# Eight-core decoder kernel: the order of the first loads, and how the last tile is finished and stored

## The diff under test

At the start the packed first weights are issued first, then the 64 KB of turned x that hold batch 0, then the identity, then the other three batches of turned x. The wait ahead of the first projection covers the first two; the identity has a semaphore of its own, waited for before the first transpose with it, and the other batches have one, waited for before batch 1 is projected.

At the end, for the last expert of the last tile of layer 1, y of the second batch goes to a bank of its own (bank 0) and `values` signals after each batch. `finish` takes the place of `add_expert` and `normalise`: it sums batch 0 and makes its statistics, then does the same with batch 1, and then normalises one after the other; GpSimd makes the inverse deviation of each batch by itself, and each batch is stored by itself (64 KB).

```diff
@@ -496,12 +496,14 @@
     tail = Tail(core, st, "rope", bank_t, bias[:, :], None, lambda b: (core.s_x, 16 * X_LOADS))
     core.take_banks(0, bank0=(s_shift, G * NB), bank1=(s_shift, G * NB), bank2=(s_pT, G * NB), bank3=(s_raw, NB),
                     bank4=(s_mov[0], 2 * NB), bank5=(s_mov[1], NB), bank6=(s_cTm, NB), bank7=(tail.x_moved, NB))
-    FIRST_LOADS = 3
+    FIRST_LOADS = 2
+    s_ident, s_xT = sem("identity_loaded"), sem("other_xT_loaded")
 
     def load(sp):
-        sp.dma_start(core.xT_all[:, :], dram["xT"]).then_inc(s_w, 16)
         sp.dma_start(first[:, :], dram["a0_first"]).then_inc(s_w, 16)
-        sp.dma_start(core.ident[:, :], dram["identity"]).then_inc(s_w, 16)
+        sp.dma_start(core.xT_all[:, 0:S], dram["xT"][:, 0:S]).then_inc(s_w, 16)
+        sp.dma_start(core.ident[:, :], dram["identity"]).then_inc(s_ident, 16)
+        sp.dma_start(core.xT_all[:, S:NB * S], dram["xT"][:, S:NB * S]).then_inc(s_xT, 16)
 
     def load_rest(sp):
         sp.dma_start(core.x_all[:, :], dram["x"]).then_inc(core.s_x, 16)
@@ -513,11 +515,13 @@
 
                 if b > 0:
                     pe.wait_ge(s_mov[0], 2 * b)
+                    pe.wait_ge(s_xT, 16)
                 pe.matmul(bank_j[0][:, 0:192], core.xT_all[:, b * S:(b + 1) * S], wqkv[:, :],
                           start=True, stop=True).then_inc(s_prj[0], 1)
             if part == 2:
 
                 pe.wait_ge(s_pad, b + 1)
+                pe.wait_ge(s_ident, 16)
                 if b > 0:
                     pe.wait_ge(s_mov[1], b)
                 for r in range(4):
@@ -1320,6 +1324,11 @@
         self.s_rs = sem("rstd_ready")
         self.s_xn = sem("xn_ready")
 
+        self.s_fin = sem("last_sum_step")
+        self.s_feps = sem("last_eps_added")
+        self.s_frs = sem("last_rstd_ready")
+        self.s_fxn = sem("last_xn_ready")
+
     def load_small(self, sp):
         for layer in range(2):
             sp.dma_start(self.b1[:, layer, :, :].rearrange("p e c -> p (e c)"), self.core.dram[f"f{layer}_b1"])\
@@ -1402,6 +1411,12 @@
 
                 return bank_h[1][:, 0:TB]
             return core.bank[at_y[i % len(at_y)]][:, (i % 2) * TB:(i % 2 + 1) * TB]
+
+        def y_of(i, t):
+            if t == HB - 1 and i == 2 * STEPS - 1:
+
+                return bank_h[0][:, 0:D]
+            return y_half(i)[:, t * D:(t + 1) * D]
 
         def tensor(pe):
             def hidden(tile, e, i):
@@ -1435,9 +1450,10 @@
                     pe.wait_ge(self.s_acc, i + 1 - len(at_y))
                 for t in range(HB):
                     for c in range(FC):
-                        mm = pe.matmul(y_half(i)[:, t * D:(t + 1) * D], self.hid[:, i % 2, c, t * S:(t + 1) * S],
+                        mm = pe.matmul(y_of(i, t), self.hid[:, i % 2, c, t * S:(t + 1) * S],
                                        self.w2[:, e, c, :], start=(c == 0), stop=(c == FC - 1))
-                mm.then_inc(self.s_y, 1)
+                    if t == HB - 1 or top2 and i % STEPS == STEPS - 1:
+                        mm.then_inc(self.s_y, 1)
 
             def quarter(k, g):
                 tile, e, i = step_of(k, g)
@@ -1589,6 +1605,27 @@
                                                  op0=ALU.mult, op1=ALU.add)
                 ins.then_inc(self.s_acc, 1)
 
+            def finish(i):
+
+                tile = i // E
+                add_bias(tile, i % E)
+                v.wait_ge(self.s_bias, i + 1)
+                for t in range(HB):
+                    at = self.acc[:, tile % 2, t, :]
+                    v.wait_ge(self.s_y, i + 1 + t)
+                    v.scalar_tensor_tensor(out=at, in0=y_of(i, t),
+                                           scalar=self.gates[:, tile % 2, t, i % E:i % E + 1], in1=at,
+                                           op0=ALU.mult, op1=ALU.add).then_inc(self.s_fin, 1)
+                    v.wait_ge(self.s_fin, 3 * t + 1)
+                    v.bn_stats(self.stats[:, t, :], at).then_inc(self.s_fin, 1)
+                    core.wait_apart(v, self.s_fin, 3 * t + 2)
+                    v.bn_aggr(self.mv[:, t, :], self.stats[:, t, :]).then_inc(self.s_fin, 1)
+                for t in range(HB):
+                    v.wait_ge(self.s_frs, t + 1)
+                    v.tensor_scalar(tokens(core.x_all, tile)[:, t * D:(t + 1) * D], self.acc[:, tile % 2, t, :],
+                                    self.mv[:, t, 0:1], self.rstd[:, t:t + 1], ALU.subtract, ALU.mult)\
+                        .then_inc(self.s_fxn, 1)
+
             def normalise(tile):
                 v.wait_ge(self.s_acc, E * (tile + 1))
                 for t in range(HB):
@@ -1624,7 +1661,9 @@
                 if e == 0 and not first:
                     choose(tile, 1)
                     normalise(tile - 1)
-                if last:
+                if last and top2:
+                    finish(i)
+                elif last:
                     add_expert(i)
                     normalise(tile)
                 elif e == E - 1:
@@ -1640,14 +1679,25 @@
                 pool.tensor_tensor(self.rstd[:, :], self.vpe[:, :], core.half_power[:, :], ALU.pow)\
                     .then_inc(self.s_rs, 1)
 
+            def last_inverse_deviation(t):
+                pool.wait_ge(self.s_fin, 3 * t + 3)
+                pool.tensor_tensor(self.vpe[:, t:t + 1], self.mv[:, t, 1:2], core.eps_tile[:, 0:1], ALU.add)\
+                    .then_inc(self.s_feps, 1)
+                pool.wait_ge(self.s_feps, t + 1)
+                pool.tensor_tensor(self.rstd[:, t:t + 1], self.vpe[:, t:t + 1], core.half_power[:, 0:1], ALU.pow)\
+                    .then_inc(self.s_frs, 1)
+
             def quarter(k, g):
                 tile, e, i = step_of(k, g)
                 if k == -1:
                     return
                 if e == 0 and i % STEPS > 0:
                     inverse_deviation(tile - 1)
-                if i % STEPS == STEPS - 1:
+                if i % STEPS == STEPS - 1 and not top2:
                     inverse_deviation(tile)
+                elif i % STEPS == STEPS - 1:
+                    for t in range(HB):
+                        last_inverse_deviation(t)
             return quarter
 
         return Phase(tensor, scalar, vector, gpsimd)
@@ -2236,12 +2286,15 @@
                 cross1.load_feats(sp, 2)
                 experts.load_w2(sp, 1)
                 cross1.load_feats(sp, 3)
-                for h in range(HALVES):
-                    sp.wait_ge(experts.s_xn, HALVES + h + 1)
-                    sp.dma_start(out[h * HB:(h + 1) * HB, :, :].rearrange("b p n -> p b n"),
-                                 core.x_all[:, h * TB:(h + 1) * TB].rearrange("p (b n) -> p b n", b=HB))\
-                        .then_inc(core.stored, 16)
-                sp.wait_ge(core.stored, 16 * HALVES)
+                sp.wait_ge(experts.s_xn, 2 * HALVES - 1)
+                sp.dma_start(out[0:NB - HB, :, :].rearrange("b p n -> p b n"),
+                             core.x_all[:, 0:(NB - HB) * D].rearrange("p (b n) -> p b n", b=NB - HB))\
+                    .then_inc(core.stored, 16)
+                for t in range(HB):
+                    b = NB - HB + t
+                    sp.wait_ge(experts.s_fxn, t + 1)
+                    sp.dma_start(out[b, :, :], core.x_all[:, b * D:(b + 1) * D]).then_inc(core.stored, 16)
+                sp.wait_ge(core.stored, 16 * (1 + HB))
 
             @block.tensor
             def _(pe):
```

## The computation

```python
def _layernorm(x, axis=-1, eps=1e-05):
    m = jnp.mean(x, axis=axis, keepdims=True)
    v = jnp.var(x, axis=axis, keepdims=True)
    return (x - m) / jnp.sqrt(v + eps)
...
    # x: (32, 128, 128) f32
    x = _layernorm(x + _L0_attn_ref(x, ...))      # first: 16 heads of 8, grouped, rotary positions
    x = _layernorm(x + _L0_xattn_ref(x, ctx_1024, ctx_1024, ...))
    x = _layernorm(x + _L0_ffn_ref(x, ...))       # 8 experts, top 1, gelu
    x = _layernorm(x + _L1_attn_ref(x, ...))
    x = _layernorm(x + _L1_xattn_ref(x, ctx_1024, ctx_1024, fside_BxSx4_0, ...))
    x = _layernorm(x + _L1_ffn_ref(x, ...))       # 8 experts, top 2, relu, 128 -> 512 -> 128
...
            logits = jnp.einsum('bsd,de->bse', x, router_w) + router_b
            ...
            gating = jax.nn.softmax(sparse_logits, axis=-1)
            h = jax.nn.relu(jnp.einsum('td,edh->eth', xf, w1) + b1[:, None, :])
            y = jnp.einsum('eth,ehd->etd', h, w2) + b2[:, None, :]
            out = jnp.einsum('etd,te->td', y, gf)
```

## The kernel as it stood

| | |
|---|---|
| time, median of 3 runs | 395.93 us |
| the profiled execution's own time | 395.95 us |
| span of its slowest core, core 4 | 394.2 us |
| spans of the 8 cores | 389.4 to 394.2 us |
| busy, of the span: PE / DVE / ACT / POOL | 91% / 70% / 53% / 12% |
| chain that ended last: PE / DVE / ACT / DMA / POOL | 66% / 22% / 5% / 1% / 1% |
| granted clock, in 40 slices | 9 tenths or more in all but 4 |

### Profiler output for the unedited kernel

One profiled execution on the slowest core, in us unless ns is written; L12 is line 12 of the kernel. 1 busy time (PEld: TensorE's weight loads), 2 busy tenths in 40 slices (PEclk: granted clock), 3 DMA queues, 4 the chain that ended last, 5 costly groups with the idle time before them and its releaser, 6 DMA issues.

```text
span 394.2 us, 9226 instructions; the slowest of 8 cores (389.4 to 394.2 us)
## 1 busy us (share of the span) xinstructions
PE 358.5 (91%) x3611; PEld 305.0 (77%) x3611; DVE 275.2 (70%) x745; ACT 209.0 (53%) x560; POOL 48.8 (12%) x99
## 2 busy tenths in 40 slices
PE   6889989989789998999999999989998977999994
PEld 2345676777679897988798979787887777999994
DVE  3679659878655578947898999458677688345633
ACT  1477565575775355557923416354656464534441
POOL 0000121100000300202105222011102030000000
PEclk9999999999999999999969987999999999999998
DMA  7999600011400100000352000005710000000000
GB/s 196 299 241 310 228 2 2 0 15 23 160 2 2 54 2 1 2 2 2 153 150 77 3 3 2 0 3 98 171 55 0 2 3 0 2 2 0 16 2 13
DMA packets 20795, 22.62 MB, mean 57 GB/s; under 512 B 3216, under 2 KB 15760, under 8 KB 20752
## 3 DMA queue, kind: packets, MB, share of 16 engines
q1 hardware_dynamic: 20752, 22.03, 19.2%
HBM read 19.66 MB, written 2.36 MB: 56 GB/s over the span
## 4 chain that ended last, share of the span: by engine, by line
PE 66%; DVE 22%; ACT 5%; issue 4%; DMA 1%; POOL 1%; SPq 0%; POOLq 0%; DVEq 0%; ACTq 0%
PE bank L1438 12%; PE bank L899 6%; PE bank L1422 5%; PE bank L939 4%; ACT probs_mem L1216 3%; PE bank L918 3%; PE bank L964 3%; PE bank L1822 3%; PE bank L1805 3%; PE bank L902 3%; PE bank L975 2%; PE bank L949 2%; PE bank L1425 2%; PE bank L537 2%; PE bank L1426 2%
## 5 line engine op out<-in xcount | busy, mean ns | idle before, releaser
L1496 ACT ACTIVATE experts_hidden<-bank,experts_b 128x256 f32<-128x256 f32 x128 | 51.6, 473 | 33.5 <-PE bank L1427 18.8
L1438 PE MATMUL bank<-experts_w,experts_hidden 128*128 128x128 f32 x512 | 62.0, 275 | 0.0
L1438 PEld LDWEIGHTS bank<-experts_w,experts_hidden 128*128 128x128 f32 x512 | 60.6, 192 | 1.2 <-ACT experts_hidden L1496 0.4
L1587 DVE SCALAR_TENSOR_TENSOR experts_acc<-bank,experts_gates,experts_acc 128x128 f32<-128x128 f32 x64 | 19.7, 347 | 40.8 <-PE bank L1438 39.8
L1202 ACT ACTIVATE ctx_mem<-bank 128x512 f32<-128x512 f32 x32 | 19.3, 603 | 33.5 <-PE bank L949 33.5
L1422 PE MATMUL bank<-xT_all,experts_w 128*128 128x256 f32 x128 | 30.6, 382 | 0.0
L1422 PEld LDWEIGHTS bank<-xT_all,experts_w 128*128 128x128 f32 x128 | 23.2, 190 | 3.8 <-issue 0.6
L1214 ACT ACTIVATE probs_mem<-bank,cross_top 128x128 f32<-128x128 f32 x64 | 18.5, 393 | 12.2 <-DVE cross_top L1082 12.2
L1216 ACT ACTIVATE probs_mem<-bank,cross_top 128x128 f32<-128x128 f32 x64 | 22.7, 383 | 3.5 <-DVE cross_top L1082 3.5
L1082 DVE TENSOR_REDUCE cross_top<-bank 128x4 f32<-128x512 f32 x32 | 20.5, 683 | 5.3 <-PE bank L918 5.3
L1094 DVE TENSOR_TENSOR probs_mem<-probs_mem,cross_inv 128x512 f32<-128x512 f32 x32 | 22.2, 694 | 1.1
(11 more groups left out here) (245 smaller groups left out, 793.4 us busy)
## 6 DMA issues: line engine op xcount, KB each, us to landing
experts_w<-in_f_w SPq DMA_DIRECT2D x8, 512.0 KB, 8.4
experts_w<-in_f_w SPq DMA_DIRECT2D x16, 256.0 KB, 5.9
box_features<-geo_mem SPq DMA_DIRECT2D x2, 1024.0 KB, 5.7
cross_feats<-box_features SPq DMA_DIRECT2D x16, 128.0 KB, 3.2
experts_b<-in_f_b SPq DMA_DIRECT2D x2, 512.0 KB, 5.7
att_wq<-in_x_wq SPq DMA_DIRECT2D x1, 512.0 KB, 8.3
att_wk<-in_x_wk SPq DMA_DIRECT2D x1, 512.0 KB, 9.0
att_wv<-in_x_wv SPq DMA_DIRECT2D x1, 512.0 KB, 10.1
```

The source lines that it names most:

```text
L1438: mm = pe.matmul(y_half(i)[:, t * D:(t + 1) * D], self.hid[:, i % 2, c, t * S:(t + 1) * S], self.w2[:, e, c, :], start=(c == 0), stop=(c = ...
L1496: act.activation(self.hid[:, i % 2, c, :], hidden_chunk(c), func, bias=self.b1[:, layer, e, c:c + 1]).then_inc(self.s_a, 1)
```

## A guess before measuring

The prediction took both ends to be bound by bare latency and the middle by TensorE. It summed 1.3 us at the start and 0.6 at the end to 1.9 us, 395.9 to 394.0 us, between 392.5 and 395.6.

## On the chip

Run time went down by 0.79%.

The kernel became a little faster: the ratio of after to before is 0.9921, with a 95% interval of 0.9901 to 0.994. On a time before of 395.9 us that is 392.8 us, 3.1 us less (2.4 to 3.9). The runs after took 392.67 to 392.76 us.

The account below looks back on a forecast made before the run.

Parts of the forecast that it names:

- the 98% for "within 2%": Whole kernel: chance 0.98 that the time stays within 2% of before; faster or slower by over 2% got 0.01 each.
- Both ends are bare latency, the middle isn't touched.: Start and end: no other work covers them, so time saved there comes off the total; the TensorE-bound middle stays unchanged.
- The start gains 1.3 us, and can't gain over 1.73.: Wait before the first projection: 1.3 us off, between 0.5 and 1.7, at most the 1.73 us of TensorE idle.
- small rows of turned x being slow: Load of batch 0's 64 KB at the start: may be as slow as the identity's, so 1.3 us was taken.
- The transposes and batch 1 come late enough for their own loads.: Start, after the first projection: the identity and the other batches of turned x should land before they are needed.
- The end gains 0.6 us: 0.1 in sum and statistics, 0.3 in the normalisation, 0.2 in the store, and the 0.70 us of GpSimd stay.: After the last expert: earlier batch 0 sum, its normalisation within GpSimd's wait, half-size last store; GpSimd's power stays behind batch 1.
- The strongest rival is the clock, with 396.5 us.: Whole span: shifting work by a microsecond lets the slowest core's clock dip last longer, eating the gain; 396.5 us.

## Review

### Why the prediction was right in its range and short in its sum

The prediction was 394.0 us, between 392.5 and 395.6; by the ratio the kernel takes 392.8 us. Range, direction and the 98% for "within 2%" held. The sum, 1.9 us, was too small by 1.2; even the lower end of the measured gain, 2.4 us, is above it. Between the slowest cores of the two traces 0.9 us of this is the start (2.2 us, forecast 1.3) and 0.3 the end (0.9, forecast 0.6). That the time still fell inside the range is in part luck: the prediction's own terms at their best, 1.7 and 0.6 us, reach only 393.6 us, and no term stands for the way from there to 392.5.

The main cause of the outcome is that the first projection of TensorE no longer waits for the identity matrix, which it doesn't read. With the identity moved to a semaphore of its own, and all else as before, the kernel took 0.9966 of the time (394.4 us, against 395.6 for the kernel before in the same set of runs): 1.3 us of the 3.1, the largest single part. With the whole new start alone it took 0.9959 (393.8 us, 1.6 us less), and with the new end alone 0.9979 (394.8 us, 0.8 us less). The two halves add up to 2.4 us; that the whole gave 3.1 their intervals allow, and no run says where the difference lies.

- **"Both ends are bare latency, the middle isn't touched."** Right. Between VectorE's first maximum and the sum of the second-last expert, the core that had the clock 0.993 in both traces took 370.14 us before and 370.14 after, and the slowest ones 373.60 and 373.60.
- **"The start gains 1.3 us, and can't gain over 1.73."** This is the term that was too small, and its bound was wrong. On the slowest core before, VectorE read the first projection at 7.18 us and reads it at 5.08 now: 2.1 us. (In time, the new start alone took 1.6 us off, 1.0 to 2.2, so the times alone allow for 1.3; the traces show more.) The 2.1 us are 1.73 of idle that the identity ended, 0.2 ahead of that idle and 0.17 in the projection. The 0.2 is an error of the bound, which was taken from the idle in the timeline, which begins at the modelled end of the matmuls on zeros, 4.31 us, but the projection now starts at 4.10, before that end. The 0.17 was not in the sum: from the start of the projection to VectorE's read it was 1.15 us and is 0.98. And the 1.3 below the bound rested on small rows of turned x being slow, which they aren't: batch 0's 64 KB landed 2.2 to 2.8 us after their issue. What makes a load late is its place: with the identity issued first it landed in 1.8 to 2.5 us, and turned x, now third, in 4.4 to 4.8.
- **Work behind the wait was taken to keep its speed.** TensorE's next transposes were slow on six of eight cores before (0.95 to 1.06 us for four of them, 0.60 and 0.61 on the other two) and are so on three after (0.80 to 1.06). From the read of the projection to VectorE's first maximum it is 5.61 us on average now, 6.00 before. On core 4, the slowest before, it gave nothing: 6.17 and 6.14 us, and 1.06 us for the transposes both times. With four more matmuls on zeros ahead of the projection they took 0.65 or 0.66 us on every core, in one trace; whether the shorter pause or the added work does it stays open. The Trainium skill, "TensorE: Matmul & The Clock Gate", in its Part 1, says that the slow clock is the default and activity releases it. The rows agree in that the slow matmuls stand at the start of the span: on core 4 after the change the same five on zeros take 2.34 us at 4.74 and 1.25 us at 7.94, while the granted clock reads 1.00 in both.
- **The core that counts.** The time is that of the slowest core, and that core had the long middle and, before, one of the latest identities (4.3 us after its issue; 3.1 to 4.4 over the cores). Now no core waits for the identity, and all eight read the projection at 5.08 to 5.20 us where it was 5.90 to 7.22. Taking away a wait that scatters over the cores is worth more where it was long: at VectorE's first maximum core 4, the latest, gained 2.1 us (13.35 to 11.22) and core 1, the earliest, 1.4 us (11.86 to 10.47).
- **"The transposes and batch 1 come late enough for their own loads."** Right: the identity has landed by 6.1 us and is first used at 6.58; the rest of turned x by 7.3 us, used at 9.8 us or later.
- **"The end gains 0.6 us: 0.1 in sum and statistics, 0.3 in the normalisation, 0.2 in the store, and the 0.70 us of GpSimd stay."** Its first three terms were right in mechanism and the fourth was wrong; the whole was small by a third. On the core with the clock 0.993 in both traces the three are 0.18, 0.25 and 0.29 us. The step on GpSimd did not stay: the power of one column takes 0.55 us where that of two took 0.70, and the wait with it fell from 1.08 to 0.94. Together 0.86 us; the kernel with the new end alone took 0.8 us off (0.3 to 1.4).
- **"The strongest rival is the clock, with 396.5 us."** It didn't come. (Half of the 4.8 us between the two cores, on top of 394.0, is 396.4.) Over all the traces the undisturbed cores' middles fall near 370, 372 and 373.6 us, before and after alike; none exceeds the longest that was there before by more than 0.1 us.

### What to carry to other kernels

A semaphore that counts several loads makes the first consumer wait for the last of them. List what the first instruction really reads, give only that to its wait, and issue it first; here the semaphore alone was worth 1.3 us of the 3.1, and a new order without it showed no gain in its one run. On a chip with eight cores read the wait on every core, as the time is that of the slowest: here one with both a long middle and a late start. And where a chain of several steps for two items ends a kernel, look at what stands behind the last item: here 0.54 of the 0.86 us came from a last normalisation of one batch (0.35 us, not 0.60) and from a last store of half the size, and only 0.18 from the earlier start of the sums.

### What the runs showed of the hardware

- The place of a load among those issued in a row sets when it lands, more than its size: 64 KB took 1.8 to 2.5 us as first, 2.1 to 2.8 as second, and 2.9 to 5.0 as third; 256 KB took 2.6 to 3.2 as first and 4.4 to 4.8 as third. The bytes ahead count for little: the third load of 64 KB took 2.9 to 4.6 us behind 264 KB and 3.1 to 5.0 behind 456.
- Matmuls near the start of the span can take nearly twice as long as the same ones a little later, while the granted clock reads 1.00 in both stretches: on core 4 after the change five on zeros took 2.34 us at 4.74 and 1.25 us at 7.94. This clock therefore doesn't show the slow stretch; durations do.
- What TensorE did before goes with it. On core 4 four transposes of 128x128 took 1.06 us at 8.97 after a wait with 1.73 us of idle, and 0.66 us at 8.42 with the wait filled by four more matmuls on zeros; with the wait filled they were fast on all eight cores, without it slow on six. No idle ahead of the projection isn't enough: after the change core 4 had none and its transposes, begun at 6.87 us, took 1.06. Nor does idle always make them slow: core 7 had 1.77 us of it before, and they took 0.61.
- The long middle of the span comes in steps that are the same from kernel to kernel: about 370.1 us at mean granted clocks of 0.992 to 1.000, 372.1 at 0.987 to 0.991 and 373.6 at 0.978 to 0.986, all three in one trace of the kernel before.
